# Edge states: last turn written out behind the loop, its second chunk gathered whole by GpSimd without look-ups

## The chip, the cores and the metric

The kernel runs on one core of one Trainium2 chip. The metric is the device time of one execution in microseconds; of several runs the median stands. The core has five engines that take their instructions in order and meet only at semaphores: TensorE (PE, with its weight loads listed apart as PEld), VectorE (DVE), ScalarE (ACT), GpSimd (POOL) and SyncE (SP). Queues on SP, ACT and POOL issue DMAs.

## What is computed

Two blocks of a network over an image batch of 8 x 128 x 64 x 64, each a mixer and a feed-forward part: an involution, a mixture of experts with capacity, a 3x3 convolution, and a mixture whose gates come from graph attention. The change touches the graph attention alone. Its reference, cut to that:

```python
h = (x_flat @ W_gat).reshape(M, HEADS, NUM_EXPERTS)         # M = 32768 nodes, 16 features each
a_src = (h * att_src).sum(-1); a_dst = (h * att_dst).sum(-1)
e = jax.nn.leaky_relu(a_src[src] + a_dst[dst], negative_slope=0.2)
e_max = jax.ops.segment_max(e, dst, num_segments=M)
ee = jnp.exp(e - e_max[dst])
denom = jax.ops.segment_sum(ee, dst, num_segments=M)
alpha = ee / (denom[dst] + 1e-16)
msg = h[src] * alpha[:, :, None]
agg = jax.ops.segment_sum(msg, dst, num_segments=M)
# layer norm, mean over heads, top 2, softmax: the gates
out = sum over experts of g * (gelu(x @ W1[e] + b1[e]) @ W2[e] + b2[e])
```

There are 524288 edges, sorted by destination before the stage that is looked at here.

## The kernel before

The program is a row of stages, each a block in which every engine has its own list of work; a block ends when all engines have reached its end. The stages are `involution_and_routing`, `experts`, `combine_conv_sort`, `partition_starts`, then `edge_states` (the stage of the change, L1643 to L1975), `join_partitions` and `gates_and_output`.

`edge_states` walks the sorted edges. Each of the 128 partitions holds 4096 edges (`FE`) and works through them in 64 chunks (`CHUNKS`) of 64 columns (`U`), two chunks to a turn, so 32 turns (`TURNS`). For each edge it needs the row of its source node: 16 features and 4 attention terms, 20 float32 (`ROW`). The 64 columns of a chunk get their rows in two ways:

- Columns 0 to 51 (`UP`) are gathered by GpSimd from `rows_dram`, one indirect DMA for each column (L1870) by the indices in `idx`. The index tile has 52 columns for each of its two buffers.
- Columns 52 to 63 (`XG` = 12) are looked up on TensorE and VectorE. A look-up is a chain. TensorE spreads the column's codes over the partitions (`spread_code`, L1751). VectorE compares them into a one-hot tile (`one_hot`, L1902). TensorE multiplies that with the node table in 16 matmuls of 512 columns (`look_up`, L1765). VectorE picks the row out with a multiply (L1927) and a reduce (L1932). A look-up on VectorE also makes the one-hot tile of the look-up two places on, so spreads and one-hots run ahead.

When all look-ups and all gathers of a chunk are there (the wait on `gath[s]` ahead of L1950), VectorE runs what is called the tail here. It copies the indices of the chunk two places on for GpSimd (L1950), forms the scores, runs maximum scans (L1956) and the differences (L1959 to L1962), waits for ScalarE's exponentials (L1835, L1836), forms the messages (L1967), and runs 20 scans (L1973) that carry the sums along. ScalarE then stores the 64 states of each partition to `res_dram` (L1840).

In the shadow of this, the same stage computes the four experts for 64 strips of 512 tokens, one strip to a chunk: TensorE L1778 and L1787, ScalarE L1825 and L1819, the store of `ys` from ScalarE's queue (L1831). On TensorE the order within a chunk is: look-ups 0 and 1, the experts, look-ups 2 to 11. On ScalarE, the exponentials of a chunk come before the experts of the next chunk, and the store of the states after them.

The buffers are two deep: GpSimd may start the gathers of chunk n + 2 when VectorE has formed the messages of chunk n (`rows_free`) and has copied the indices (`idx_ready`). All engines but ScalarE and SyncE run the 32 turns as one hardware loop; these two run 31 and have the last turn written out behind it.

`join_partitions` (L1979 on) mends the sums at the partitions' borders; its first load (L2013) reads what the last store of `edge_states` wrote. `gates_and_output` gathers the end states of all nodes (256 indirect DMAs, L2181), forms the gates, and adds the weighted experts.

Of the kernel before, what the change touches and what calls it, by code (L numbers as in the profile page):

```python
# [9 lines left out]
ALU = mybir.AluOpType  # L10
# [4 lines left out]
I32 = mybir.dt.int32  # L15

P = 128
# [915 lines left out]
NH, NE = 4, 4  # L933
HF = NH * NE
# [5 lines left out]
BIG = 1e30  # L940
# [674 lines left out]
COMP = HF + NH  # L1615
# [27 lines left out]
def edge_states(nc, passed, rows, srcs, cont, v, res, hn, ys, ident, att_src, w, nodes, adst):  # L1643


    U, XG = 64, 12
    UP = U - XG
# [4 lines left out]
    with ExitStack() as ctx:  # L1652
# [150 lines left out]

# [55 lines left out]
        @block.gpsimd  # L1859
        def _(pool):  # L1860
            nc.gpsimd.iota(lowi[:], pattern=[[P, HG]], base=0, channel_multiplier=1).then_inc(made, 1)
            nc.gpsimd.iota(highi[:], pattern=[[1, HS]], base=0, channel_multiplier=0).then_inc(made, 1)
            pool.sem_inc(rows_free, 2)
            with pool.Fori(0, TURNS) as i:
                for s in range(2):
                    pool.wait_ge(rows_free, 2 * i + s + 1)
                    pool.wait_ge(idx_ready, 2 * i + s + 1)
                    pool.sem_inc(passed, 1)
                    for u in range(UP):
                        nc.gpsimd.indirect_dma_start(row[:, s, u], None, rows,  # L1870
                                                     bass.IndirectOffsetOnAxis(ap=idx[:, s, u:u + 1], axis=0)
                                                     ).then_inc(gath[s], 16)
            for s in range(2):
                pool.wait_ge(gath[s], 16 * UP * TURNS)

        @block.vector
        def _(dve):
# [8 lines left out]
            for s in range(2):  # L1886
                nc.vector.tensor_copy(idx[:, s], allidx[:, s * U:s * U + UP]).then_inc(idx_ready, 1)
            looked_up = allidx[:, 0:FE].rearrange("p (n u) -> p n u", u=U)[:, :, UP:]
# [25 lines left out]
            K = 18  # L1914
            with dve.Fori(0, TURNS) as i:
                for s in range(2):
                    n = 2 * i + s
                    link = Chain(dve, chain, K * n)
                    link(nc.vector.tensor_copy(code[:, 1 - s], codei[:, 0, bass.ds(n + 1, 1)].rearrange(
# [4 lines left out]
                    for j in range(XG):  # L1924
# [13 lines left out]
                                                 aprod[:].rearrange("p u (h e) -> p u h e", e=NE), AX.X, ALU.add))  # L1938
                    link(nc.vector.tensor_copy(mx[:, 0], mx[:, U]))
                    link(nc.vector.tensor_copy(dst[:, 0], dst[:, U]))  # L1940
                    dve.wait_ge(fload[s], 32 * i + 32)
                    link(nc.vector.tensor_scalar(neg[:], same[:, s], BIG, -BIG, ALU.mult, ALU.add))
                    for h in range(NH):
                        last = nc.vector.tensor_tensor_scan(dst[:, 1:, h], same[:, s], vd[:, s, :, h],
                                                            dst[:, 0, h:h + 1], ALU.mult, ALU.add)
                    link(last)
                    dve.sem_inc(slot_free, 1)
                    dve.wait_ge(gath[s], 16 * UP * i + 16 * UP)

                    nc.vector.tensor_copy(idx[:, s], allidx[:, bass.ds((2 * i + s + 2) * U, UP)]  # L1950
                                          ).then_inc(idx_ready, 1)
                    link(nc.vector.tensor_tensor(score[:], row[:, s, :, HF:], dst[:, 1:], ALU.add))
                    link(nc.vector.scalar_tensor_tensor(out=lrel[:], in0=score[:], scalar=0.2, in1=score[:],
                                                        op0=ALU.mult, op1=ALU.max))
                    for h in range(NH):
                        last = nc.vector.tensor_tensor_scan(mx[:, 1:, h], neg[:], lrel[:, :, h], mx[:, 0, h:h + 1],  # L1956
                                                            ALU.add, ALU.max)
                    link(last)
                    link(nc.vector.tensor_tensor(dx[:, 0], mx[:, 0:U], neg[:].unsqueeze(2).broadcast_to([P, U, NH]),  # L1959
                                                 ALU.add))  # L1960
                    link(nc.vector.tensor_tensor(dx[:, 0], dx[:, 0], mx[:, 1:], ALU.subtract))
                    link(nc.vector.tensor_tensor(dx[:, 1], lrel[:], mx[:, 1:], ALU.subtract))  # L1962
                    dve.sem_inc(dx_ready, 1)  # L1963
                    dve.wait_ge(stored[s], 16 * i + 16)
                    link(nc.vector.tensor_copy(st[:, s, :, COMP:], mx[:, 1:]))
                    dve.wait_ge(ex_ready, n + 1)
                    link(nc.vector.tensor_tensor(msg[:], row[:, s, :, 0:HF].rearrange("p u (h e) -> p u h e", e=NE),  # L1967
                                                 ex[:, 1].unsqueeze(3).broadcast_to([P, U, NH, NE]), ALU.mult))
                    dve.sem_inc(rows_free, 1)
                    for c in range(COMP):  # L1970
                        h = c // NE if c < HF else c - HF
                        add = msg[:, :, c // NE, c % NE] if c < HF else weight[:, :, h]
                        last = nc.vector.tensor_tensor_scan(st[:, s, :, c], ex[:, 0, :, h], add,  # L1973
                                                            st[:, 1 - s, U - 1, c:c + 1], ALU.mult, ALU.add)
                    link(last)  # L1975
                    dve.sem_inc(st_ready, 1)
                    assert link.n == K, link.n

# [463 lines left out]
```

## Time and profile before

| | us |
|---|---|
| median of 3 runs | 8130.51 |
| the three runs | 8129.3, 8130.51, 8148.41 |
| profiled execution, its own time | 8119.96 |
| its span, first to last instruction | 8118.2 |
| edge_states in the profile, first gather to last scan | 3427.5 to 7658.6 |
| join_partitions | 7662.5 to 7680 |
| gates_and_output | 7680 to 8118 |

Times in rows of the profile are microseconds from the start of the span. In a row of the timeline stand the start, the duration (of a group, from its first start to its last end), the engine, the line, the operation, the tile written and the tiles read, and in brackets how long the engine sat idle before and what released it. A run of equal instructions is merged to one row with its count behind an x. In the rows by line, the idle time before a group stands behind the bar.

### The profile page before, as it was taken

How to read it: one execution, taken by the hardware profiler on the slowest of the kernel's cores; microseconds unless marked ns; L12 is line 12 of the kernel's file. 1: busy time of each engine (PE TensorE's matmuls, PEld its weight loads, DVE VectorE, ACT ScalarE, POOL GpSimd, SP SyncE). 2: the span in 40 equal slices, each digit the busy share in tenths (PEclk: the TensorE clock that was granted, in tenths of full speed). 3: DMA queues.
4: the chain of work that ended last, by engine and by line, in shares of the span. 5: the costliest groups of instructions: out<-in, count | busy, mean ns of one | idle time of the engine just before them, and what ended most of it. 6: DMA issues, size and time to landing. Idle time of an engine off the chain costs nothing. (4 is left out here: it accounts for less than half of the span.)

```text
span 8118.2 us, 97223 instructions
## 1 busy us (share of the span) xinstructions
PE 7127.6 (88%) x34853; PEld 5237.2 (65%) x34853; DVE 5290.3 (65%) x7812; ACT 2133.9 (26%) x4196; POOL 5031.3 (62%) x4822
## 2 busy tenths in 40 slices
PE   8887888699959999489999999999999999999668
PEld 5666666466624444267777777777777777777457
DVE  6666656477765443167777777777777677777588
ACT  5555665344412121011111111111111111111110
POOL 2343333577735553477777777777777777777473
PEclk9998999799979999799999999999999999999889
DMA  7111111222133343551111211111111121111257
GB/s 188 55 59 53 49 49 69 83 59 58 41 100 88 86 71 46 58 62 42 42 42 41 50 45 42 42 42 42 42 42 41 44 50 42 42 42 42 80 190 271
DMA packets 464347, 533.44 MB, mean 66 GB/s; under 512 B 243520, under 2 KB 386302, under 8 KB 441346
## 3 DMA queue, kind: packets, MB, share of 16 engines
q1 hardware_dynamic: 295202, 327.93, 15.2%
q0 software_dynamic: 149632, 72.60, 7.0%
q10 hardware_dynamic: 19296, 130.03, 4.0%
q8 instruction: 134, 2.20, 0.1%
q14 instruction: 83, 0.68, 0.0%
HBM read 263.12 MB, written 278.84 MB: 67 GB/s over the span
## 5 line engine op out<-in xcount | busy, mean ns | idle before, releaser
L1870 POOL DMA_INDIRECT e_row<-rows_dram,e_idx x3328 | 3164.3, 951 | 1022.5 <-issue 1013.9
L1765 PE MATMUL e_found<-e_pieces,e_hot 128*128 128x512 f32 x12288 | 3043.8, 400 | 0.0
L1765 PEld LDWEIGHTS e_found<-e_pieces,e_hot 128*128 128x128 f32 x12288 | 2245.7, 188 | 498.4
L1902 DVE TENSOR_TENSOR e_hot<-e_spread,e_lows 128x1024 fp32r<-128x1024 f32 x770 | 935.2, 1215 | 300.5 <-PE e_spread L1751 293.9
L1927 DVE TENSOR_TENSOR e_prod<-e_found,e_pick 128x512 f32<-128x512 f32 x768 | 530.2, 690 | 799.8 <-PE e_found L1765 794.4
L1835 ACT ACTIVATE e_ex<-e_dx 128x512 f32<-128x512 f32 x64 | 38.5, 601 | 2936.2 <-DVEq L1963 2936.2
L1932 DVE TENSOR_REDUCE e_row<-e_prod 128x16 f32<-128x512 f32 x768 | 785.3, 1023 | 0.0
L1778 PE MATMUL e_bank<-e_h,e_w 128*128 128x512 f32 x1024 | 521.0, 634 | 176.4 <-ACT e_hid L1825 176.4
L799 POOL DMA_INDIRECT yb_dram<-b_y,b_home x320 | 547.6, 1711 | 206.8 <-issue 103.9
L309 POOL COPY a_xr<-a_xp 128x1573 f32<-128x1573 f32 x104 | 208.4, 2009 | 701.3 <-DVE a_xp L593 404.6
L1787 PEld LDWEIGHTS e_bank<-e_w,e_hid 128*128 128x128 f32 x4096 | 498.7, 195 | 101.0 <-issue 101.0
L431 PE MATMUL a_bank<-a_taps,a_shared 128*128 128x100 f32 x2704 | 393.2, 285 | 162.7 <-ACT a_so L496 153.0
L1306 PE MATMUL c_conv<-c_xp,c_w 128*128 128x512 f32 x1152 | 517.3, 603 | 0.0
L1787 PE MATMUL e_bank<-e_w,e_hid 128*128 128x128 f32 x4096 | 496.8, 278 | 0.0
L1154 POOL DMA_INDIRECT v_dram<-c_ad,keep_first_i x256 | 257.7, 1007 | 356.5 <-ACT c_ad L1379 159.4
L431 PEld LDWEIGHTS a_bank<-a_taps,a_shared 128*128 128x128 f32 x2704 | 347.9, 197 | 195.8 <-ACT a_so L496 178.3
L318 POOL DMA_INDIRECT xb_dram<-a_so,a_sidx x256 | 300.9, 1175 | 237.7 <-DVE a_sidx L650 156.5
L1778 PEld LDWEIGHTS e_bank<-e_h,e_w 128*128 128x128 f32 x1024 | 188.5, 200 | 368.9 <-ACT e_hid L1825 252.1
L1751 PEld LDWEIGHTS e_spread<-keep_ident,e_code 128*128 128x128 f32 x1540 | 285.9, 189 | 184.4 <-DMA e_att<-in_conv_att_src 109.2
L1751 PE MATMUL e_spread<-keep_ident,e_code 128*128 128x128 f32 x1540 | 296.8, 274 | 119.5 <-DMA e_att<-in_conv_att_src 109.1
L1306 PEld LDWEIGHTS c_conv<-c_xp,c_w 128*128 128x128 f32 x1152 | 215.9, 192 | 280.1 <-issue 279.2
L1476 DVE TENSOR_TENSOR c_xs<-c_xs,c_rl 128x512 f32<-128x512 f32 x64 | 44.4, 694 | 532.2 <-ACT c_rl L1336 531.9
(393 smaller groups left out, 10008.2 us busy)
## 6 DMA issues: line engine op xcount, KB each, us to landing
ys_dram<-e_y ACTq DMA_DIRECT2D x64, 1024.0 KB, 3.9
f_ye<-ys_dram SPq DMA_DIRECT2D x64, 1024.0 KB, 6.2
e_row<-rows_dram,e_idx POOLq DMA_INDIRECT x3328
res_dram<-e_st ACTq DMA_DIRECT2D x64, 768.0 KB
xb_dram<-a_blanks SPq DMA_DIRECT2D x8, 2580.0 KB
b_tok<-xb_dram SPq DMA_DIRECT2D x80, 258.0 KB, 2.8
a_xr<-in_x SPq DMA_DIRECT2D x8, 2048.0 KB, 9.3
a_xs<-in_x SPq DMA_DIRECT2D x8, 2048.0 KB, 8.2
```

The source lines that it names most:

```text
L318: nc.gpsimd.indirect_dma_start(xb, bass.IndirectOffsetOnAxis(ap=sidx[:, t:t + 1], axis=0), ht[:, t], None, bounds_check=SLOTS - 1, oob_is_ ...
L431: mm = nc.tensor.matmul(bank[6 + v % 2][:, (b - b0) * G * NOUT:(b - b0 + 1) * G * NOUT], xt[:, u % 3, z % 4, :], taps[:, z, :], start=True ...
L799: nc.gpsimd.indirect_dma_start(yb, bass.IndirectOffsetOnAxis(ap=home[:, n % 4, k:k + 1], axis=0), y[:, n % 2, k], None, bounds_check=M - 1 ...
L1306: mm = nc.tensor.matmul(convb[n % 2][:], w9[:, k], xp[:, i % 2, 8 * s + a:8 * s + a + 8, b:b + W], start=(k == 0), stop=(k == K3 * K3 - 1))
L1751: nc.tensor.matmul(spread[:], code[:, s, j:j + 1].broadcast_to([P, P]), ident[:], start=True, stop=True).then_inc(code_spread, 1)
L1765: mm = nc.tensor.matmul(found[k % 2][:].rearrange("p s c -> p (s c)"), hot[:, k % 2, g], pieces[:, q, g].rearrange("p s c -> p (s c)"), st ...
L1778: nc.tensor.matmul(bank[m % UPB][:], w1[:, e, f * P:(f + 1) * P], h[:, s], start=True, stop=True).then_inc(up_psum, 1)
L1787: mm = nc.tensor.matmul(bank[UPB + n % DNB][:, t], hid[:, n % 2, f, t], w2[:, n % NE, f], start=(f == 0), stop=(f == NF1 - 1))
L1870: nc.gpsimd.indirect_dma_start(row[:, s, u], None, rows, bass.IndirectOffsetOnAxis(ap=idx[:, s, u:u + 1], axis=0)).then_inc(gath[s], 16)
L1902: nc.vector.tensor_tensor(hot[:, k % 2], spread[:].unsqueeze(1).broadcast_to([P, HG, P]), lows[:].unsqueeze(2).broadcast_to([P, HG, P]), A ...
L1927: nc.vector.tensor_tensor(prod[:, k % 2], found[k % 2][:], pick[:, j].unsqueeze(2).broadcast_to([P, HS, HF]), ALU.mult).then_inc(masked, 1)
L1932: nc.vector.tensor_reduce(row[:, s, UP + j, 0:HF], prod[:, k % 2].rearrange("p s c -> p c s"), AX.X, ALU.add).then_inc(picked, 1)
```

## The change

`edge_states` runs 31 turns in the loops of TensorE, GpSimd and VectorE, and the 32nd is written out behind each loop.

In that last turn the first chunk (chunk 62) is as before. The second chunk (chunk 63) has no look-ups: GpSimd gathers all of its 64 columns. TensorE and VectorE skip the twelve look-ups of it, the codes and picks that belong to them, and the product with `att` that gives looked-up rows their attention terms. One spread (for the one-hot tile that chunk 62 still makes in advance) stays.

The index tile is 64 columns wide instead of 52, and the copies that fill it copy 64 columns. In the last turn the index copies are left out: they were for chunks that do not exist. Waits on `gath[1]` count 64 gathers for the last chunk. ScalarE and SyncE are unchanged.

```diff
-        idx = sb("idx", [P, 2, UP], I32)
+        idx = sb("idx", [P, 2, U], I32)
...
-            with pe.Fori(0, TURNS) as i:
+            def turn_of(i, looked_up):
...
                 for s in range(2):
-                    for j in range(2):
-                        look_up(XG * s + j)
+                    if s < looked_up:
+                        for j in range(2):
+                            look_up(XG * s + j)
+                    else:
+                        pe.wait_ge(hot_ready, XG * (CHUNKS - 1) + 1)
+                        spread_code(XG + 1)
                     up(STEP * s)
...
-                    for j in range(2, XG):
-                        look_up(XG * s + j)
-            pe.wait_ge(hot_ready, XG * CHUNKS + 1)
-            spread_code(1)
+                    if s < looked_up:
+                        for j in range(2, XG):
+                            look_up(XG * s + j)
+
+            with pe.Fori(0, TURNS - 1) as i:
+                turn_of(i, 2)
+            turn_of(TURNS - 1, 1)
...
-            with pool.Fori(0, TURNS) as i:
+            def gather(i, s, columns):
+                pool.wait_ge(rows_free, 2 * i + s + 1)
+                pool.wait_ge(idx_ready, 2 * i + s + 1)
+                pool.sem_inc(passed, 1)
+                for u in range(columns):
+                    nc.gpsimd.indirect_dma_start(row[:, s, u], None, rows,
+                                                 bass.IndirectOffsetOnAxis(ap=idx[:, s, u:u + 1], axis=0)
+                                                 ).then_inc(gath[s], 16)
+
+            with pool.Fori(0, TURNS - 1) as i:
                 for s in range(2):
...
-            for s in range(2):
-                pool.wait_ge(gath[s], 16 * UP * TURNS)
+                    gather(i, s, UP)
+            gather(TURNS - 1, 0, UP)
+            gather(TURNS - 1, 1, U)
+            pool.wait_ge(gath[0], 16 * UP * TURNS)
+            pool.wait_ge(gath[1], 16 * UP * (TURNS - 1) + 16 * U)
...
-            with dve.Fori(0, TURNS) as i:
-                for s in range(2):
-                    n = 2 * i + s
-                    link = Chain(dve, chain, K * n)
+            def chunk(i, s, looked_up, ended):
+                n = 2 * i + s
+                link = Chain(dve, chain, K * n)
+                if looked_up:
...
+                dve.wait_ge(gath[s], 16 * UP * i + 16 * (UP if looked_up else U))
+
+                if not ended:
+                    nc.vector.tensor_copy(idx[:, s], allidx[:, bass.ds((2 * i + s + 2) * U, U)]
                                           ).then_inc(idx_ready, 1)
...
+            with dve.Fori(0, TURNS - 1) as i:
+                for s in range(2):
+                    chunk(i, s, True, False)
+            chunk(TURNS - 1, 0, True, True)
+            chunk(TURNS - 1, 1, False, True)
```

How the instructions stand, place by place. First GpSimd, the whole stage. Before, the loop holds both chunks of every turn:

```order
L1864 ISA
L1870 DMA e_row<-rows_dram,e_idx 128x20 x52
L1866 REGISTER_ALU
L1870 DMA e_row<-rows_dram,e_idx 128x20 x52
L1864 REGISTER_ALU
L1864 COMPARE_AND_BRANCH
```

After, 52 and 64 gathers stand behind the loop's branch:

```order
L1880 ISA
L1876 DMA e_row<-rows_dram,e_idx 128x20 x52
L1872 REGISTER_ALU
L1876 DMA e_row<-rows_dram,e_idx 128x20 x52
L1880 REGISTER_ALU
L1880 COMPARE_AND_BRANCH
L1876 DMA e_row<-rows_dram,e_idx 128x20 x116
```

So the last chunk has 12 gathers more, and 116 gathers in a row have no branch among them. Next TensorE, the end of the stage. Before, the turn ends with look-ups, up to the loop's branch:

```order
L1760 REGISTER_ALU
L1751 MATMUL e_spread<-keep_ident,e_code 128x128
L1765 MATMUL e_found<-e_pieces,e_hot 128x512 x16
L1758 REGISTER_ALU
L1758 COMPARE_AND_BRANCH
L1751 MATMUL e_spread<-keep_ident,e_code 128x128
L1652 UNCONDITIONAL_BRANCH
```

After, the last look-up of chunk 62 is followed by one spread, the experts of chunk 63 and the end:

```order
L1751 MATMUL e_spread<-keep_ident,e_code 128x128
L1765 MATMUL e_found<-e_pieces,e_hot 128x512 x16
L1751 MATMUL e_spread<-keep_ident,e_code 128x128
L1778 MATMUL e_bank<-e_h,e_w 128x512 x4
L1787 MATMUL e_bank<-e_w,e_hid 128x128 x8
L1778 MATMUL e_bank<-e_h,e_w 128x512 x2
L1787 MATMUL e_bank<-e_w,e_hid 128x128 x8
L1778 MATMUL e_bank<-e_h,e_w 128x512 x2
L1787 MATMUL e_bank<-e_w,e_hid 128x128 x16
L1652 UNCONDITIONAL_BRANCH
```

The twelve look-ups of chunk 63, two ahead of the experts and ten behind them, are gone. Last VectorE, from the scans that end a turn's first chunk into its second chunk. Before:

```order
L1973 SCALAR_TENSOR_TENSOR e_st<-e_ex,e_st,e_weight 128x64 x4
L1627 REGISTER_ALU
L1919 ISA
L1919 COPY e_code<-e_codei 128x12
L1627 ISA
L1921 ISA
L1921 COPY e_high<-e_codei 128x12
L1627 REGISTER_ALU
L1922 TENSOR_TENSOR e_pick<-e_highs,e_high 128x384
L1627 REGISTER_ALU
L1927 TENSOR_TENSOR e_prod<-e_found,e_pick 128x512
```

After, the same place in the turn behind the loop:

```order
L1986 SCALAR_TENSOR_TENSOR e_st<-e_ex,e_st,e_weight 128x64 x4
L1951 COPY e_mx<-e_mx 128x4
L1952 COPY e_dst<-e_dst 128x4
L1954 TENSOR_SCALAR e_neg<-e_same 128x64
L1956 SCALAR_TENSOR_TENSOR e_dst<-e_same,e_dst,e_vd 128x64 x4
L1965 TENSOR_TENSOR e_score<-e_row,e_dst 128x256
L1966 SCALAR_TENSOR_TENSOR e_lrel<-e_score 128x256
```

Chunk 62's scans are followed at once by the short steps of chunk 63 that need no rows, and the next instruction that reads rows (`e_score`) stands right behind them.

## Rows read from the trace of the kernel before

**Rows 1.** The costliest groups: line, engine, count, busy us, mean ns, idle before.
```profile
L1870 POOL DMA_INDIRECT e_row<-rows_dram,e_idx x3328 | 3164.3, 951 | 1022.5 <-issue 1013.9
L1765 PE MATMUL e_found<-e_pieces,e_hot 128*128 128x512 f32 x12288 | 3043.8, 400 | 0.0
```
**Rows 2.** Waits within the stage: who waited for whom, us in total, times, longest.
```profile
POOL e_row L1870 <- issue: 1013.9, 3327, 0.3
...
POOL j_di L2021 <- POOLq L1652: 56.9, 1, 56.9
```
**Rows 3.** Busy time in stretches: PE, PEld, DVE, ACT, POOL, granted clock, DMA, GB/s.
```profile
7519.00:7585.00 66.00, 63.24 (x297) 49.12 (x296) 46.06 (x80) 11.28 (x16) 49.91 (x53) 0.97 0.17 36
7585.00:7645.00 60.00, 54.47 (x264) 42.66 (x262) 42.35 (x67) 11.28 (x16) 15.78 (x17) 1.00 0.11 34
7645.00:7680.00 35.00, 1.20 (x5) 0.55 (x5) 18.77 (x80) 1.59 (x4) 3.10 (x5) 0.52 0.07 24
```
**Rows 4.** Timeline of TensorE over the stage's last chunk.
```profile
7573.47 3.98 PE L1765 MATMUL e_found<-e_pieces,e_hot 128*128 128x512 f32 x16
...
7585.20 1.88 PE L1778 MATMUL e_bank<-e_h,e_w 128*128 128x512 f32 x4
7589.92 1.98 PE L1778 MATMUL e_bank<-e_h,e_w 128*128 128x512 f32 x4 [2.84 <-ACT e_hid L1825]
...
7638.10 3.98 PE L1765 MATMUL e_found<-e_pieces,e_hot 128*128 128x512 f32 x16
```
**Rows 5.** Timeline of GpSimd: gather 1 of the stage, gathers 1 and 52 of chunk 63.
```profile
3427.52 1.05 POOL L1870 DMA_INDIRECT e_row<-rows_dram,e_idx  x1 [8.69 <-DVE e_idx L1887]
...
7540.97 0.94 POOL L1870 DMA_INDIRECT e_row<-rows_dram,e_idx  x1 [0.30 <-issue]
...
7604.71 0.95 POOL L1870 DMA_INDIRECT e_row<-rows_dram,e_idx  x1 [0.30 <-issue]
```
**Rows 6.** Timeline of VectorE: messages of chunk 61, end of chunk 62, tail of chunk 63.
```profile
7521.64 1.22 DVE L1967 TENSOR_TENSOR e_msg<-e_row,e_ex 128x1024 f32<-128x1024 f32 x1 [0.69 <-ACT e_weight L1836]
...
7593.24 1.07 DVE L1973 TENSOR_TENSOR_SCAN e_st<-e_ex,e_st,e_weight 128x64 f32<-128x64 f32 x4
...
7645.67 0.17 DVE L1939 COPY e_mx<-e_mx 128x4 f32<-128x4 f32 x1
...
7647.77 0.42 DVE L1952 TENSOR_TENSOR e_score<-e_row,e_dst 128x256 f32<-128x256 f32 x1
...
7657.54 1.07 DVE L1973 TENSOR_TENSOR_SCAN e_st<-e_ex,e_st,e_weight 128x64 f32<-128x64 f32 x4
```
**Rows 7.** Timeline of ScalarE: exponentials of chunks 0 and 62, last store of experts.
```profile
3542.61 0.60 ACT L1835 ACTIVATE e_ex<-e_dx 128x512 f32<-128x512 f32 x1 [46.72 <-DVEq L1963]
...
7586.93 0.60 ACT L1835 ACTIVATE e_ex<-e_dx 128x512 f32<-128x512 f32 x1 [45.98 <-DVEq L1963]
...
7603.15 0.35 ACTq L1831 DMA_DIRECT2D ys_dram<-e_y  x1
```
**Rows 8.** The 256 gathers of gates_and_output, from issue to landing.
```profile
DMA to landing us min/median/max: 2.2/2.6/7.1
```
**Rows 9.** Timeline of join_partitions: a gather on GpSimd and its reader on VectorE.
```profile
7672.38 0.94 POOL L2027 DMA_INDIRECT j_rr<-res_dram,j_gi  x1 [4.91 <-DVE j_gi L2084]
...
7674.83 0.17 DVE L2096 COPY j_d<-j_rr 128x16 f32<-128x16 f32 x1 [1.39 <-DMA j_rr<-res_dram,j_gi]
```
**Rows 10.** The gathers of gates_and_output as a group.
```profile
L2181 POOL DMA_INDIRECT f_st<-res_dram,keep_last_i x256 | 250.7, 979 | 78.3 <-issue 78.3
```
**Rows 11.** Waits from 7600 us on: who waited for whom.
```profile
PE f_bank L2193 <- DVE f_g L2309: 71.9, 1, 71.9
...
DVE f_mh L2267 <- DMA f_st<-res_dram,keep_last_i: 51.0, 3, 34.0
```
**Rows 12.** Timeline, start of the stage: the two longest of its 3328 gathers.
```profile
3458.83 4.50 POOL L1870 DMA_INDIRECT e_row<-rows_dram,e_idx  x1 [0.31 <-issue]
...
3463.64 4.72 POOL L1870 DMA_INDIRECT e_row<-rows_dram,e_idx  x1 [0.30 <-issue]
```

More of the change, by code:

```diff
@@ L1863, in _ @@
             pool.sem_inc(rows_free, 2)
-            with pool.Fori(0, TURNS) as i:
-                for s in range(2):
[L1866 to L1872, printed above, removed]
-            for s in range(2):
-                pool.wait_ge(gath[s], 16 * UP * TURNS)
+            def gather(i, s, columns):
[7 more added lines that the diff above has]
+            with pool.Fori(0, TURNS - 1) as i:
+                for s in range(2):
+                    gather(i, s, UP)
[3 more added lines that the diff above has]
+            pool.wait_ge(gath[1], 16 * UP * (TURNS - 1) + 16 * U)
         @block.vector
@@ L1938, in _ @@
                                                  aprod[:].rearrange("p u (h e) -> p u h e", e=NE), AX.X, ALU.add))
[L1939 to L1950, printed above, removed]
-                                          ).then_inc(idx_ready, 1)
-                    link(nc.vector.tensor_tensor(score[:], row[:, s, :, HF:], dst[:, 1:], ALU.add))
-                    link(nc.vector.scalar_tensor_tensor(out=lrel[:], in0=score[:], scalar=0.2, in1=score[:],
-                                                        op0=ALU.mult, op1=ALU.max))
@@ L1955, in _ @@
[L1955 to L1976, printed above, removed]
@@ L1977, in _ @@
-                    assert link.n == K, link.n
+                link(nc.vector.tensor_copy(mx[:, 0], mx[:, U]))
+                link(nc.vector.tensor_copy(dst[:, 0], dst[:, U]))
+                dve.wait_ge(fload[s], 32 * i + 32)
+                link(nc.vector.tensor_scalar(neg[:], same[:, s], BIG, -BIG, ALU.mult, ALU.add))
+                for h in range(NH):
+                    last = nc.vector.tensor_tensor_scan(dst[:, 1:, h], same[:, s], vd[:, s, :, h],
+                                                        dst[:, 0, h:h + 1], ALU.mult, ALU.add)
@@ new lines, in chunk @@
+                link(last)
+                dve.sem_inc(slot_free, 1)
+                dve.wait_ge(gath[s], 16 * UP * i + 16 * (UP if looked_up else U))
+                if not ended:
+                    nc.vector.tensor_copy(idx[:, s], allidx[:, bass.ds((2 * i + s + 2) * U, U)]
+                                          ).then_inc(idx_ready, 1)
+                link(nc.vector.tensor_tensor(score[:], row[:, s, :, HF:], dst[:, 1:], ALU.add))
+                link(nc.vector.scalar_tensor_tensor(out=lrel[:], in0=score[:], scalar=0.2, in1=score[:],
+                                                    op0=ALU.mult, op1=ALU.max))
@@ new lines, in chunk @@
+                for h in range(NH):
+                    last = nc.vector.tensor_tensor_scan(mx[:, 1:, h], neg[:], lrel[:, :, h], mx[:, 0, h:h + 1],
+                                                        ALU.add, ALU.max)
+                link(last)
+                link(nc.vector.tensor_tensor(dx[:, 0], mx[:, 0:U], neg[:].unsqueeze(2).broadcast_to([P, U, NH]),
+                                             ALU.add))
+                link(nc.vector.tensor_tensor(dx[:, 0], dx[:, 0], mx[:, 1:], ALU.subtract))
@@ new lines, in chunk @@
+                link(nc.vector.tensor_tensor(dx[:, 1], lrel[:], mx[:, 1:], ALU.subtract))
+                dve.sem_inc(dx_ready, 1)
+                dve.wait_ge(stored[s], 16 * i + 16)
+                link(nc.vector.tensor_copy(st[:, s, :, COMP:], mx[:, 1:]))
+                dve.wait_ge(ex_ready, n + 1)
+                link(nc.vector.tensor_tensor(msg[:], row[:, s, :, 0:HF].rearrange("p u (h e) -> p u h e", e=NE),
+                                             ex[:, 1].unsqueeze(3).broadcast_to([P, U, NH, NE]), ALU.mult))
@@ new lines, in chunk @@
+                dve.sem_inc(rows_free, 1)
+                for c in range(COMP):
+                    h = c // NE if c < HF else c - HF
+                    add = msg[:, :, c // NE, c % NE] if c < HF else weight[:, :, h]
+                    last = nc.vector.tensor_tensor_scan(st[:, s, :, c], ex[:, 0, :, h], add,
+                                                        st[:, 1 - s, U - 1, c:c + 1], ALU.mult, ALU.add)
+                link(last)
+                dve.sem_inc(st_ready, 1)
+                assert link.n == (K if looked_up else K - 5), link.n
```

2 lines of the change are left out of this document (1 added, 1 removed).

## The prediction, made before the changed kernel ran

> **What bounds the kernel now.** The change lies at the end of `edge_states`, so I read that stage first by its costliest groups and its waits, then the last 140 us by the timeline of each engine, and last the stages behind it.
>
> Two engines are almost full in this stage. GpSimd issues 3328 gathers of 0.951 us [rows 1] with 0.30 us between two, and all its idle time inside the stage is that gap, 3327 times: no wait for free rows or for indices shows [rows 2]. That is 1013.9/3327 + 0.951 = 1.256 us for a gather and 65.3 us for a chunk. TensorE is busy 63.24 of 66 us in the last full stretch [rows 3]. Its look-ups set the pace of VectorE: the exponentials of chunk 0 start at 3542.61 and those of chunk 62 at 7586.93 [rows 7], 65.2 us a chunk. GpSimd takes (7540.97 - 3427.52)/63 = 65.3 us a chunk [rows 5].
>
> So the two run side by side at one pace, and what matters is how far apart they are. GpSimd ends its last gather at 7605.66 and then idles 56.9 us [rows 2, 5]. The look-ups of the last chunk end on TensorE at 7642.08 [rows 4], and the last tail on VectorE runs from 7647.77 to 7658.61 [rows 6]. The last gathered row lies there some 40 us before it is read. The end of the stage is thus set by TensorE's look-ups, not by GpSimd. Everything behind starts from it: the last store, then `join_partitions`, one chain of short steps, then `gates_and_output`.
>
> Within that last stage the start is set by its own gathers: VectorE waits three times for them, 51.0 us in total, and TensorE waits 71.9 us for the first gates [rows 11]. Both begin when the stage begins, so a shift of the start shifts the whole.
>
> **The change, part by part.**
>
> *Removed: the twelve look-ups of chunk 63.* Two stood ahead of the experts, from the end of the last look-up of chunk 62 at 7577.45 to 7585.20, and ten behind them, up to 7642.08 [rows 4]. VectorE's last tail no longer waits for any. It leaves chunk 62 at 7593.24 + 1.07 = 7594.31 [rows 6]. The short steps that need no rows took 7647.77 - 7645.67 = 2.10 us [rows 6]. VectorE is then ready at about 7596.4 and waits for GpSimd. Nothing is queued behind this wait on VectorE but its own tail; ScalarE waits for that tail, and so does the end of the block.
>
> *Added: twelve gathers of chunk 63.* The 52 gathers run from 7540.97 to the start of the last at 7604.71 [rows 5]; 63.74/51 = 1.25 us each. Twelve more cost 15.0 us, so the last one starts at 7604.71 + 15.0 = 7619.71. Before, these 15 us would have been idle time of GpSimd; now they are on the path, all of them. The landing of a gather of this stage shows nowhere, since its reader is always late. The 256 gathers behind take 2.2 to 7.1 us from issue, 2.6 in the median [rows 8]; the one in `join_partitions` started at 7672.38 and released its reader at 7674.83, 2.45 us [rows 9]. I take 2.6: the rows are of the same kind, and DMA traffic is lighter here than in the last stage. The ends of the range are 2.2 and 7.1. The Trainium skill, "DMA: Bandwidth & Descriptors", section "Anatomy of one DMA — SWDGE (gpsimd) path", gives about 2.0 us fixed plus bytes over 436e3; for 128 rows of 80 bytes that is an estimate of 2.02 us, which would make the time 0.6 us shorter. The median of [rows 8] stands above it.
>
> *The tail.* From the start of the scores to the end of the scans it takes 7658.61 - 7647.77 = 10.84 us [rows 6], with ScalarE's exponentials in it, and nothing in it changes.
>
> The sum: 7619.71 + 2.6 + 10.84 = 7633.15 instead of 7658.61, **25.5 us earlier**. the look-ups, (7585.20 - 7577.45) + (7642.08 - 7603.15) = 46.7 us [rows 4, 7], leave the path, but the path falls only as far as GpSimd, which comes 15 us later than it did.
>
> *The experts of chunk 63* keep their place behind the look-ups of chunk 62. Their first two matmul groups now start at 7577.5 instead of 7585.20. ScalarE can take them only after the exponentials of chunk 62, at 7586.93 [rows 7], so the next start stays at 7589.92 [rows 4]. TensorE idles some 10 us before it. When TensorE does next to nothing, the granted clock is 0.52 [rows 3], the level of 1.2 GHz instead of 2.4. The rest of the experts took 7603.15 - 7589.92 = 13.2 us at full clock; at half clock all of it would take 26.5 us and end at 7616.4. ScalarE has to be free for the last exponentials, and these come after the last row has landed at 7619.71 + 2.6 = 7622.3. So I cost this at nothing, under a cover of at least 5.9 us; without it, it would cost what exceeds it. The store of 1 MB of `ys` may then come as late as 7616, beside the last gathers; that is in the 7.1 us end of the landing.
>
> *The wider index copies* add 12 columns to a copy of 0.2 us, on VectorE, which waits for TensorE in every look-up: nothing. The copies left out in the last turn, the register arithmetic that falls away behind the loop, and the spread that takes the place of a look-up's: nothing, for the same 26 us in which VectorE waits for GpSimd (7596.4 to 7622.3). A delay of TensorE or VectorE on the first pass over the code behind the loop is hidden by these 26 us as well.
>
> *GpSimd's code behind the loop* has no such cover. GpSimd comes to it after chunk 61, near 7475, with 116 gathers to issue. A gap there shows in full. The trace has no exit of such a loop with GpSimd busy. The loop's back edge was taken 31 times with no gap over 0.3 us [rows 2]; the 256 gathers in a row of the last stage took 0.979 us and 0.306 us of gap, 1.285 us each [rows 10]. By the latter the 116 would cost 116 x 0.03 = 3.5 us more, though there GpSimd issues beside heavy VectorE work. I take 0 to 3.5 and expect 0. The Trainium skill, "Runtime: NRT & Kernel Launch", section "Instruction fetch mechanics", says that code is fetched ahead in sequence and that a taken branch to code outside the fetched window stalls the engine. By that rule straight code behind the loop would be no dearer than the loop; [rows 2] show no stall at the back edge either.
>
> **From span to time.** The profiled execution took 8119.96 us; with 25.5 less it would take 8094.5. The median of the runs is 8130.51, 10.6 above the profile. I take the gain off the median: **8105.0 us**. A measurement of this kernel can tell about 0.3% from no change, that is 24.4 us or a time below 8106.1. The forecast lies just beyond.
>
> **The rivals.**
>
> *TensorE is further behind than in the profile.* The gain is the distance between TensorE's end and GpSimd's. TensorE's clock dips (0.97 in the last full stretch [rows 3]) slow the look-ups and not the gathers. If the 10.6 us by which the runs exceed the profile are lost there, the gain is 36 us and the time 8094. The bound: VectorE formed the messages of chunk 61 by 7522.86 and GpSimd began chunk 63 at 7540.97 [rows 5, 6], so TensorE may lag 18.1 us more before GpSimd must wait for free rows. The most is 25.5 + 18.1 = 43.6 us, 8087. For it: two paces that are set by different things. Against: the other stages use TensorE too and can lose those 10.6 us.
>
> *GpSimd is later than in the profile, or TensorE earlier.* Each us takes one off the gain. Landing at 7.1 instead of 2.6 costs 4.5; the slower pace of [rows 10] 3.5; a few us of drift over 64 chunks come on top. Together 8 to 13 us: a gain of 12 to 17, time 8113 to 8118, within 0.3%. Against it: the gathers keep to 0.30 us of gap throughout.
>
> *Slower: GpSimd stalls in its 116 gathers.* If the code behind the loop, or contention, makes each 0.22 us dearer or holds the row up once for more than 25.5 us, the gathers end later than the look-ups did, and the kernel is slower. The place is GpSimd between 7475 and 7620. The nearest price is that of the two longest gathers, 4.50 and 4.72 us at the stage's start [rows 12]; six or seven such would be needed. One stall of 40 us would give 8145. Nothing like it shows in 3326 other gathers, or in the 256 in a row.
>
> *It does not do what it says:* the tail waits for something else. What is next behind the gathers is ScalarE with the experts; even at half clock it is done 5.9 us before it is needed. This would take only a few us from the gain and is in the second rival.
>
> **How the numbers follow.** The forecast with small shifts to both sides (gain 20 to 31) has 0.52; of it I put 0.34 beyond 24.4 us and 0.18 within. TensorE further behind (gain 31 to 44): 0.22. GpSimd later (gain under 20): 0.23. Slower by over 0.3%: 0.03. So faster 0.56, within 0.3% 0.41, slower 0.03. The range takes in the bound of the first rival and the end of the second: 8087 to 8118. The forecast's own range is 8099.5 to 8110.5.
>
> **What the profile of the changed kernel would show.** GpSimd issues 64 gathers in the last chunk at 1.25 us, and the first of them starts near 7541. VectorE's last scores are released by a gather's landing, 2.2 to 3 us after the start of the last gather, after a wait of about 26 us. TensorE's last matmul of the stage comes near 7603 to 7616. The first step of `join_partitions` comes near 7637 instead of 7662.5, and what follows keeps its length of 456 us. Wrong would be: a gap among the 116 gathers; exponentials of chunk 63 that wait for ScalarE; a last stage that is longer; a VectorE that does not wait for the gathers at all.

## The result, and the profile after

| | before | changed |
|---|---|---|
| median of 6 runs each | 8135.01 us | 8096.77 us |
| lowest to highest | 8129.3 to 8148.41 | 8093.16 to 8104.57 |
| span of the profiled execution | 8118.2 | 8094.3 |

The ratio is 0.9955 with a 95% interval of 0.9944 to 0.9966: 38 us faster, 28 to 46. The forecast was 8105.0, 25.5 us faster, in a range of 8087 to 8118. Sign and range held. The gain was half as large again in the timed runs, while between the spans of the two profiled executions it was 23.9 us. The difference lies on the side of before: its profiled execution took 8119.96 us, 15.1 less than the median of its timed runs, and that of the changed kernel 8096.05, 0.7 less than its median.

The profiled execution of the changed kernel shows the end of the stage as it was forecast. GpSimd's timeline, the first and the last gather of chunk 63 (they answer to [rows 5]):

```profile
7541.35 0.95 POOL L1876 DMA_INDIRECT e_row<-rows_dram,e_idx  x1 [0.30 <-issue]
...
7620.27 0.95 POOL L1876 DMA_INDIRECT e_row<-rows_dram,e_idx  x1 [0.30 <-issue]
```

VectorE's timeline from the end of chunk 62 to the end of the stage (to [rows 6]):

```profile
7574.65 1.08 DVE L1986 TENSOR_TENSOR_SCAN e_st<-e_ex,e_st,e_weight 128x64 f32<-128x64 f32 x4
7575.87 0.31 DVE L1951 COPY e_mx<-e_mx 128x4 f32<-128x4 f32 x1
...
7622.59 0.42 DVE L1965 TENSOR_TENSOR e_score<-e_row,e_dst 128x256 f32<-128x256 f32 x1 [44.86 <-DMA e_row<-rows_dram,e_idx]
...
7632.36 1.07 DVE L1986 TENSOR_TENSOR_SCAN e_st<-e_ex,e_st,e_weight 128x64 f32<-128x64 f32 x4
```

The scores wait 44.86 us for the landing of a gathered row. So a gather sets the end here. The last one lands 7622.59 - 7620.27 = 2.32 us after its start, and the tail (from the scores to the end of the last scans, at 7632.36 + 1.07 = 7633.43) takes 7633.43 - 7622.59 = 10.84 us, what it took before. The first fence shows the gaps of GpSimd over the whole stage, with the 116 gathers behind the loop among them; the second shows the start of the next stage (7662.51 before):

```profile
POOL e_row L1876 <- issue: 1018.1, 3339, 0.3
```
```profile
7637.33 0.33 SPq L2032 DMA_DIRECT2D j_ends<-res_dram  x1
```

No gap is above 0.3 us. From the start of `join_partitions` to the end of the span it is 8094.3 - 7637.33 = 457.0 us, against 455.7 before. The stages behind took 1.3 us longer, so of the 25.2 us by which they start earlier 23.9 are left.

Two things differ from the forecast. First, VectorE waits 45 us for GpSimd, not 26, because it was done with chunk 62 at 7575.73 and not at 7594.31. TensorE and VectorE were thus 18.6 us ahead of where they were in the profile of before, while GpSimd stands within 0.4 us of its old place (7541.35 and 7540.97). Second, TensorE's experts of chunk 63:

```profile
7559.22 1.88 PE L1778 MATMUL e_bank<-e_h,e_w 128*128 128x512 f32 x4
7571.32 3.78 PE L1778 MATMUL e_bank<-e_h,e_w 128*128 128x512 f32 x4 [10.22 <-ACT e_hid L1832]
7574.90 3.10 PE L1787 MATMUL e_bank<-e_w,e_hid 128*128 128x128 f32 x16
...
7583.06 3.73 PE L1787 MATMUL e_bank<-e_w,e_hid 128*128 128x128 f32 x32
```

After an idle gap of 10.22 us the first groups take 3.78 and 3.10 us; in chunk 63 of before, where the granted clock reads 1.00, the same two took 1.98 and 1.95. From 7577 to 7587 the clock reads 0.99 again. The experts end at 7586.8, 36 us before the last gathered row lands: the cover that the forecast named was there.

### The profile page after: what moved, and what is told of

Its sections match the earlier page's. It is cut to its first block and busy times, and to the rows that moved or that the text cites. A ratio compares the mean times of both kernels' runs of the same rounds, so it can differ in the third digit from the quotient of the medians.

```text
span 8094.3 us, 96644 instructions
## 1 busy us (share of the span) xinstructions
PE 7067.2 (87%) x34637; PEld 5186.6 (64%) x34637; DVE 5247.6 (65%) x7769; ACT 2135.0 (26%) x4196; POOL 5041.1 (62%) x4834
## 5 line engine op out<-in xcount | busy, mean ns | idle before, releaser
L1765 PE MATMUL e_found<-e_pieces,e_hot 128*128 128x512 f32 x12096 | 2995.6, 400 | 0.0
L1765 PEld LDWEIGHTS e_found<-e_pieces,e_hot 128*128 128x128 f32 x12096 | 2210.5, 188 | 490.2
L1164 POOL DMA_INDIRECT keys<-dsts_dram,keep_last_i x256 | 261.4, 1021 | 210.9 <-DVE c_frst L1448 95.6
```

Of the source, the lines that this page charges most:

```text
L1765: mm = nc.tensor.matmul(found[k % 2][:].rearrange("p s c -> p (s c)"), hot[:, k % 2, g], pieces[:, q, g].rearrange("p s c -> p (s c)"), st ...
```

## The experiments

The question was where the other 12.7 us of the timed gain came from. There were four theories:

- **A.** The gain is the distance between the end of TensorE's look-ups and GpSimd's last gather, as the profile of before shows it: 25.5 us.
- **B.** It is that distance, but dips of TensorE's clock (stretches at the lower granted clock) make it another one in every execution, and in the timed runs it was larger.
- **C.** The last turn behind the loop or the wider index tile speeds TensorE or VectorE up in itself (the 18.6 us above could be that).
- **D,** which came later: the dips come from the place where TensorE waits for ScalarE.

All times below are medians, and each set of kernels was compared with runs of before on its own chip.

### The changed kernel again, and its parts alone

> The changed kernel once more, beside the others of this call. Theory A (the gain is the distance between the end of TensorE's look-ups and GpSimd's last gather as the profile of before shows it): 25.5 us faster than before. Theory B (in timed runs TensorE's clock dips hold the look-ups back further than in that profile, and the gathers not): 30 to 43.6 us faster. Theory C (the last turn behind the loop, or the wider index tile, makes TensorE or VectorE faster in itself): about 38 us as well, but then one of the next two kernels shows some 12 us alone.

Measured on a second chip: 8101.28 us (11 runs, 8097.43 to 8103.98) against 8115.19 for before (21 runs, 8100.89 to 8127.29), ratio 0.9983 (0.9974 to 0.9992). The gain is 14 us, which is neither theory's number. But look at the spread. Before moves over 26 us, the changed kernel over 6.6. A third chip gave, at the end of the study:

> The changed kernel, beside the two above, on their chip. By the theory its times lie close together, since GpSimd's pace does not follow TensorE's clock, while those of before spread over some 25 us: 8101 us with 7 us between the lowest and the highest.

Measured: 8101.01 us (8092.41 to 8103.20) against 8129.45 (17 runs, 8111.8 to 8154.6), ratio 0.9959 (0.9944 to 0.9973), a gain of 28 us. So the changed kernel takes 8097, 8101 and 8101 us on three chips, and before 8135, 8115 and 8129 (on the two chips of the later experiments 8115 both times). The gain is made in the main by where before happens to be.

The traces show the same within single executions. From the first gather of the stage to the first load of `join_partitions`, the changed kernel took 4209.3, 4208.4 and 4208.2 us (first profile, e1, e11). The profile of before took 4235.0, and two kernels that keep all look-ups and 52 gathers, e2 and e5 below, 4243.1 and 4224.2. Against 4209 that is 26, 34 and 15 us. In the changed kernel the waits for the last gathered row differ (44.9, 20.3 and 26.1 us) and the length does not: in these three executions GpSimd sets the end, wherever TensorE stands. The 4 us between its medians lie, as far as these executions show, ahead of the stage: its first gather starts at 3428.0, 3433.8 and 3435.5.

The last turn written out behind the loops, alone, with all look-ups and 52 gathers:

```diff
-            with pe.Fori(0, TURNS) as i:
+            with pe.Fori(0, TURNS - 1) as i:
+                turn_of(i, 2)
+            turn_of(TURNS - 1, 2)
```

(and likewise on GpSimd and VectorE)

> The last turn is written out behind the loops of TensorE, GpSimd and VectorE, with all look-ups and 52 gathers as before; the index tile stays 52 wide. Theories A and B: no change, within 3 us of before. Theory C: 10 us or more faster. The rival of a stall of GpSimd behind the loop: a gap above 0.3 us among the last 104 gathers in the trace, though it would not show in the time, since GpSimd has 40 us to spare here.

Measured: 8114.28 against 8115.19, ratio 0.9998 (0.9989 to 1.0007). GpSimd's gaps in its trace:

```profile
POOL e_row L1878 <- issue: 1012.3, 3322, 0.3
...
POOL e_row L1878 <- DVEq L1984: 1.5, 5, 0.3
```

No gap is above 0.3 us. Five of them are waits for free rows, 1.5 us in all: in this execution, the slowest of the eleven, TensorE was so late that GpSimd had to wait for it at times. The wider tile alone (`idx` of 64 columns and copies of 64 in the kernel before):

> Before, with only the index tile and its copies 64 columns wide instead of 52. Theories A and B: no change, within 3 us. Theory C (the shifted layout or the copies change the pace of the stage): some us faster or slower.

Measured: 8115.78 against 8114.54, ratio 0.9999 (0.9990 to 1.0008). Neither part changes the time by itself, and the lead of 18.6 us is not a mark of the changed kernel: from the first gather to the exponentials of chunk 62 it took 4140.3 us in its first profile, but 4164.0 in e1 and 4158.0 in e11, against 4159.4 in before. Theory C is out.

### The distance, measured in timed runs

```diff
+                for u in range(extra):      # 48 or 64 in the last chunk, else 0
+                    nc.gpsimd.indirect_dma_start(spare[:, u], None, rows,
+                                                 bass.IndirectOffsetOnAxis(ap=idx[:, s, u % UP:u % UP + 1], axis=0)
+                                                 ).then_inc(spared, 16)
                 for u in range(UP):
```

> Before, with 48 more gathers of 1.25 us (into a tile that nobody reads) ahead of the 52 of the last chunk. GpSimd's last gather then starts at 7604.71 + 60.0 = 7664.7 in the times of the profile, and lands at 7667.3, where the tail began at 7647.8. Theory A: 19.5 us slower than before. Theory B with 12 us more of lag: 7 us slower; with the most of 18.1 us: 1 to 2 us slower. It measures the distance in timed runs, not only in the profiled one.

> The same with 64 more gathers: the last starts at 7604.71 + 80.0 and lands at 7687.3. Theory A: 39.5 us slower than before. Theory B with 12 us more of lag: 27 us slower. Both: 20 us more than with 48, since by then every gather is on the path.

Measured, in one set with e1: 48 more gathers 8150.42 (ratio 1.0041, 1.0027 to 1.0055), which is 35 us slower; 64 more 8163.40 (1.0060, 1.0047 to 1.0074), 48 us slower. The timed gain of e1 on this chip was 14 us, 11.6 less than the profile's, so the distance from the landing of gather 52 to the tail, 7647.77 - (7604.71 + 2.6) = 40.46 us in the profile, was 28.9 us here. From that, 60 - 28.9 = 31 and 80 - 28.9 = 51 us slower follow. Measured are 35 and 48. Both agree with the gain of 14 within their intervals, though they lie 13 us apart where 20 were expected; taken by themselves they give distances of 25 and 32 us. The distance was smaller on this chip than in the profile, not larger: theory B had expected it larger, so it holds in its mechanism and failed in its sign.

### What sets the end after the change

Two kernels gather fewer rows in the last chunk and leave the others as they were, so their output is not the reference's:

```diff
-            gather(TURNS - 1, 1, U)
+            gather(TURNS - 1, 1, 52)        # or 28
```

> The changed kernel with 52 gathers instead of 64 in the last chunk; the twelve rows that are left out stay as the chunk before left them, so the output is not the reference's. If GpSimd's last gather sets the end of the stage: 12 x 1.25 = 15.0 us faster than the changed kernel of the same chip (8101.3 us), so about 8086. If something else had taken over (ScalarE with the experts, VectorE): less, down to nothing.

> The same with 28 gathers, 36 fewer than the changed kernel; the rows left out are not the reference's. By gathers alone it would be 45.0 us faster than the changed kernel. What is late next is ScalarE: in the trace of the changed kernel it is ready for the last exponentials 21.3 us after those of chunk 62 began. In the first trace of the changed kernel that gives 36 us, in the second (e1) 11.8 us. With the distance of the timed runs on this chip (a gain of 14 us, so the look-ups end 11.6 us earlier against GpSimd than in the profile of before) it gives 29 us: about 8072.

Measured on a further chip: 8086.01 us with 52 (ratio to before 0.9964, 0.9951 to 0.9978), as expected, and 8080.93 with 28 (0.9952, 0.9939 to 0.9966), 9 us short of the expectation. The 15 us of the first twelve gathers are taken against the changed kernel's 8101.28 on the other chip; the two ratios to before give 15 us as well, with intervals that leave some 2 to 29. The next 24 gathers brought 5 us of their 30. ScalarE's timeline with 28 gathers says why:

```profile
7619.39 0.35 ACTq L1838 DMA_DIRECT2D ys_dram<-e_y  x1
...
7620.26 1.28 ACT L1842 ACT_TABLE_LOAD   x1 [0.90 <-ACT e_y L1826]
7621.55 0.60 ACT L1842 ACTIVATE e_ex<-e_dx 128x512 f32<-128x512 f32 x1
```

The last exponentials start right behind the table load, without idle time: ScalarE takes them after the experts, and these hang on TensorE's pace again. With that, the times spread again, 8065 to 8091.

The trace of the kernel with 52 gathers shows the same. It is of the slowest of its five executions (8095.68 us). VectorE's last scores start at 7614.65 without a wait, some 3 us after the last row can have landed (its gather starts at 7608.8), and then VectorE waits for ScalarE:

```profile
7625.17 0.60 ACT L1842 ACTIVATE e_ex<-e_dx 128x512 f32<-128x512 f32 x1
```
```profile
7626.21 1.22 DVE L1980 TENSOR_TENSOR e_msg<-e_row,e_ex 128x1024 f32<-128x1024 f32 x1 [7.71 <-ACT e_weight L1843]
```

So with 52 gathers ScalarE can already set the end where TensorE is late. Whether gathers set it in the four faster executions no trace shows; the median of 15 us is in keeping with it. That GpSimd sets the end with 64 gathers rests on the waits of the first profile, e1 and e11.

The balance between the two engines can be put elsewhere. Four look-ups and 60 gathers in the last chunk:

```diff
-            gather(TURNS - 1, 1, U)
+            gather(TURNS - 1, 1, [*range(UP), *range(UP + FEW, U)])     # FEW = 4
...
-                chunk(TURNS - 1, 1, False, True)
+                chunk(TURNS - 1, 1, FEW, True)
```

> The changed kernel with four look-ups and 60 gathers in the last chunk. GpSimd ends 5.0 us earlier. The look-ups end eight times 3.96 = 31.7 us earlier than in before. With the distance of the timed runs on this chip (28.9 us between the landing of gather 52 and the start of the last tail) they end 2.8 us before gather 52 lands, so GpSimd still decides: 5 us faster than the changed kernel, 19 faster than before. Were the distance that of the profile of before, 40.4 us: look-ups 8.7 us after gather 52, GpSimd 10.0 after it, still 5 us faster. With 53 us, as in the first timed runs: 6 us slower than the changed kernel.

Measured: 8095.99 us (11 runs, 8091.69 to 8099.21) against 8114.54, ratio 0.9975 (0.9966 to 0.9984), which is 19 us faster than before. Against the changed kernel's 8101.28 it is 5 us, but these are two chips, and the intervals of the ratios overlap; the step from 14 to 19 is in keeping with the 5.0 us, not proof of it. From the first gather to the first load of `join_partitions` its trace has 4205.2 us, 3 to 4 less than the changed kernel's three. VectorE still waits for gathered rows there:

```profile
7621.56 0.43 DVE L1966 TENSOR_TENSOR e_score<-e_row,e_dst 128x256 f32<-128x256 f32 x1 [12.83 <-DMA e_row<-rows_dram,e_idx]
```

### Holding TensorE back

```diff
                 def look_up(k):
...
+                    if k % XG in (2, 3):
+                        nc.tensor.matmul(found[k % 2] ..., hot[:, k % 2, 0], pieces[:, 0, 0] ..., start=True, stop=True)
                     for g in range(HG):
```

> Before, with two more matmuls of 512 columns in each chunk (one repeated ahead of the look-ups 2 and 3; the result is unchanged). A look-up of 16 matmuls and a spread takes 3.96 us, so one more costs about 0.23 us and a chunk 0.47 us. If the end of the stage hangs on TensorE: 64 x 0.47 = 30 us slower than before.

> The changed kernel with the same extra matmuls. If GpSimd's gathers set the end, and TensorE's lag only has to stay below the point at which GpSimd waits for free rows (18.1 us in the profile of before, 29.6 us by the timed distance of this chip): 0 to 3 us slower than the changed kernel, so some 40 us faster than the kernel of e9. If TensorE sets the pace in the changed kernel as well: 30 us slower.

Measured: before with the extra matmuls takes 8185.35 us (ratio 1.0064, 1.0049 to 1.0079), 56 us slower instead of 30. The changed kernel with them takes 8153.67 (1.0028, 1.0015 to 1.0040), 53 us slower than without, where 0 to 3 were expected. Both numbers failed, and the trace shows where. The added matmuls have their price: from one spread to the next 4.20 us instead of 3.96. But the experts behind the gap read as follows (kernel of e9, TensorE's timeline, and its granted clock in two stretches there as the last figure but two):

```profile
7607.70 3.78 PE L1781 MATMUL e_bank<-e_h,e_w 128*128 128x512 f32 x4 [2.80 <-ACT e_hid L1828]
7611.27 3.20 PE L1790 MATMUL e_bank<-e_w,e_hid 128*128 128x128 f32 x16
```
```profile
7605.00:7627.00 22.00, 19.30 (x94) 14.63 (x95) 12.68 (x31) 10.98 (x16) 15.46 (x17) 0.84 0.18 49
7608.00:7611.00 3.00, 3.00 (x4) 1.21 (x4) 3.00 (x13) 0.91 (x2) 2.39 (x3) 0.50 0.06 6
```

The first group takes the same 3.78 us as behind the 10 us gap above, the second 3.20 against 3.10. TensorE waits 2.80 us for ScalarE, and the clock is then 0.50, the lower of its two levels (1.2 GHz), for the next groups. The time from one chunk's exponentials to the next is 66 us or longer in 56 cases of 63 in e9, while in the profile of before 64.3 to 64.8 us is the rule and only 20 of 63 are above 65.3. So besides the matmuls' own 30 us it was the clock behind the gap that cost; in the profiled execution, the slowest of the six by 21 us, it fell almost every time. In the changed kernel, too, this went past the point that the forecast named, where GpSimd must wait for free rows (waits within the stage, kernel of e10):

```profile
POOL e_row L1879 <- issue: 1004.7, 3297, 0.3
...
POOL e_row L1879 <- DVEq L1985: 86.6, 42, 3.3
```

GpSimd waits 42 times, 86.6 us in total. When it waits it follows TensorE, and a slower TensorE then costs the changed kernel as much as before. The gain should then be the most that it can be. Between the two profiled executions it is 8205.9 - 8161.0 = 44.9 us, against the forecast's bound of 43.6. Between the medians it is 31.7, with both kernels spread widely (29 and 43 us); perhaps not every execution is at that point all the time, which no trace shows.

### Filling the gap

The same stretch can be found twice in before itself, once with dips of the clock and once without (columns as in [rows 3]; then TensorE's first group behind the gap in the first of them, to set against 1.98 us at 7589.92 in [rows 4]):

```profile
7518.00:7540.00 22.00, 19.24 (x96) 13.37 (x95) 15.12 (x39) 10.32 (x16) 16.82 (x18) 0.92 0.15 26
7585.00:7603.00 18.00, 15.16 (x86) 10.86 (x85) 12.73 (x35) 9.88 (x15) 13.73 (x15) 1.00 0.11 9
```
```profile
7523.59 3.68 PE L1778 MATMUL e_bank<-e_h,e_w 128*128 128x512 f32 x4 [2.76 <-ACT e_hid L1825]
```

Both hold the experts of one chunk and an idle gap of 2.8 us. Over the whole stage the two always go together: in the 20 long chunks of before this first group takes 3.37 to 3.78 us, in the other 43 it takes 1.98 or 1.99. If the gap is the cause, work put into it must end the dips:

```diff
                     up(STEP * s)
+                    pe.wait_ge(y_ready, TURN * i + (STEP * s + 1))
+                    for _ in range(9):
+                        nc.tensor.matmul(bank[UPB][:], pieces ..., pieces ..., start=True, stop=True)
                     for n in range(STEP * s, STEP * (s + 1)):
```

(The added wait only holds the nine matmuls until ScalarE has emptied the bank that they write.)

> Before, with nine more matmuls of 512 columns (0.24 us each, into a bank that is overwritten) at the place in each chunk where TensorE waits 2.8 us for ScalarE's first outputs of the experts; the result is unchanged. In the profile of before, chunks take 64.4 to 64.8 us, but 21 of 63 take 65.8 to 67.6, in all 38.8 us more, and in those the first matmuls behind this gap run at the lower clock. Theory D: the idle gap lets the clock drop, this is what holds TensorE back against GpSimd and what the gain of the change is made of. Then before alone gets 20 to 39 us faster, and since GpSimd's 52 gathers bound it, no further than 15 us below the changed kernel (8101): 8086 to 8095, as fast as the changed kernel or faster. If the drops come from elsewhere: no change, or some us slower where the added matmuls delay the experts.

(A count of the rows gives 20 chunks above 65.3 us, not 21.) Measured: 8081.87 us (5 runs, 8080.26 to 8086.98) against 8114.89 for before, ratio 0.9961 (0.9947 to 0.9974). That is 4 us below the expected 8086 to 8095. The kernel before, with useless matmuls in it and without the change, is 33 us faster than before and 15 to 19 below the changed kernel's medians on its three chips (the two never ran on one), and its times lie within 7 us. TensorE's timeline around the filled gap, its wait in total (176.4 us in before), and VectorE at the last chunk:

```profile
7553.21 2.61 PE L1797 MATMUL e_bank<-e_pieces 128*128 128x512 f32 x9
7556.67 1.98 PE L1778 MATMUL e_bank<-e_h,e_w 128*128 128x512 f32 x4 [0.84 <-ACT e_hid L1829]
7558.49 1.95 PE L1787 MATMUL e_bank<-e_w,e_hid 128*128 128x128 f32 x16
```
```profile
PE e_bank L1778 <- ACT e_hid L1829: 40.9, 63, 0.8
```
```profile
7615.02 0.19 DVE L1954 COPY e_idx<-e_allidx 128x52 int32 x1 [0.85 <-DMA e_row<-rows_dram,e_idx]
```

The groups behind the gap take 1.98 and 1.95 us, every one of the 63 chunks takes 64.3 to 65.0 us, and over 4120 us of the stage (3500 to 7620) the granted clock reads 1.00, the level of 2.4 GHz; over 3500 to 7640 of before it reads 0.99. The last tail now waits 0.85 us for a gathered row: TensorE has come up to GpSimd, and the distance that the change lives on is gone. Theory D stands: with the idle time taken out of the gap, the dips are gone. What is not shown is why the same gap is followed by a dip in some chunks of before and not in others. The Trainium skill, "TensorE: Matmul & The Clock Gate", section "Part 1: The HAM clock gate (the "warmup" mystery)", says that the clock follows how busy the engine has been. These rows agree: the same four matmuls take 1.98 us after filled time, and up to 3.78 after idle time.

Filling the gap in the changed kernel as well, or together with fewer look-ups, was not tried. In e12 the last tail waits for a gathered row already, so GpSimd's gathers would probably be the bound of either, and it should take moving gathers back to TensorE, not away from it.

## Why the prediction was right

**The mechanism, step by step.** The look-ups set the end before; GpSimd sets it after: shown by the wait for a gathered row of 44.86 us, and of 20.3 and 26.1 us in e1 and e11. In e6, 12 gathers fewer give 15 us in the median, but its one trace has ScalarE as the bound. Twelve gathers at 1.25 us: they took 78.92/63 = 1.253 us each. The landing was taken as 2.6 us and was 2.32, below the median of [rows 8] and above the 2.02 estimated from the Trainium skill, "DMA: Bandwidth & Descriptors", section "Anatomy of one DMA — SWDGE (gpsimd) path". The tail was taken as 10.84 and was 10.84. The end of the last scans was forecast at 7633.15 and came at 7633.43. The code behind the loop was put at 0 in a range of 0 to 3.5 us and cost 0, by the gaps of the changed kernel and of e2. The experts of chunk 63 stayed under their cover, at a low clock for two groups only, not for all. One reading was off: 7603.15 as the start of the ten look-ups is ScalarE's store, TensorE starts them at 7602.32, so 47.5 us left the path and not 46.7. The sum does not use that figure.

**The size.** 25.5 us were forecast off the median and 38 were measured. The term that was off is the one that the sum took from one execution: where TensorE stood against GpSimd. The gain was 38, 14 and 28 us on three chips. The first rival had this mechanism, its bound, and 0.22 of the chance, and its 36 us for that set of runs was close. It was right that the profile lay 10.6 us below the median because of TensorE's dips in this stage, as far as e12 can show it: without the dips the spread of before shrinks from 25 to 7 us (of 9 and 5 runs). No timed run of the first set has a trace that shows it there. What the forecast missed is that the distance is a quantity with a spread of its own: taken from the profile it was 13 us too small on one chip and 12 too large on another. Its own range of 20 to 31 us was too narrow, and held only the 28 of the third chip; the outer one, 13 to 44, held all three. How near 25.5 us comes to a measured gain is therefore luck of the chip and of the profiled execution; the mechanism is not.

**The verdict against 0.3%.** The chance of 0.56 for faster by more than 24.4 us was for a gain near that line. On two of three chips the gain is beyond it, on one within.

**The rivals.** GpSimd stalling behind the loop: no gap in 116 gathers, nor in the 104 of e2. The tail waiting for something else: it waits for the gathers in all three profiled executions of the changed kernel. ScalarE next in line: confirmed by e7, some 9 us sooner than its expectation had it, and in one execution by e6.

**The experiments' own misses.** e9 and e10 expected the matmuls' price alone, and the clock behind the gap cost some 26 us on top of it in the medians. It was this miss that led to e12, whose times are below those of the changed kernel, though on another chip. e3 and e4 had expected 20 us between them and gave 13.

## What to carry to other kernels

Where two engines run side by side at almost one pace, moving work between them at the end gains the distance between their ends, and that distance is not a constant: read it from several executions, or measure it by adding work to the idle engine until the time moves. Look at the spread of the runs too. A kernel whose times spread over 25 us hangs on something that varies, and here it was TensorE's clock behind a 2.8 us wait in every chunk. Before work is moved off an engine, see what its idle gaps cost it: nine useless matmuls in the gap brought 33 us on their chip, twelve look-ups fewer 14 to 38 on theirs.

## What the runs showed of the hardware

Behind a wait of 2.8 us, TensorE's next two groups took 1.98 and 1.95 us in chunks of before without a dip, and 3.78 and 3.20 in one of e9 with the granted clock at 0.50. The share of long chunks, with a slowed first group, was 20 of 63 in the profile of before and at least 56 of 63 in that of the same kernel with two more matmuls a chunk. With nine matmuls in the gap (2.61 us by their row) and a wait of 0.8 left, it was none.

In the traces here GpSimd's indirect gathers of 128 x 20 elements kept about 1.25 us each, in a loop and out of it, where they did not wait for free rows.
